# Splitting the scaled inputs on VectorE for the first group, and moving all parts from SBUF to SBUF

## What was changed

VectorE splits group 0's second set with a copy, a subtraction, a copy and a subtraction, each over 750 columns; ScalarE and TensorE no longer do that. For every group the DRAM tensor `split` is gone: each half of the stack is filled by six transfers from `part` in SBUF straight to `stack` in SBUF, each 32 partitions by two sets. For group 0 half 0 is filled ahead of the units and half 1 behind the first four row loads. For the later groups half 0 is filled in units 54 to 59 of the group before, and half 1 in units 0 to 5 of the group itself, one transfer a unit; before, the stores were at unit 46 and both loads at unit 51. ScalarE's first cut of a group now waits for the transfers into the stack instead of the stores to DRAM.

```diff
--- before.py
+++ after.py
@@ -87,6 +87,7 @@
 BANK, PART = 512, SEQ // 2
 REST_AT, BC_AT = (19, 31), 44
 ODD, REP = 2, SEQ + 2
+STACK_DMAS = 6 * 16
 
 
 class Group:
@@ -147,19 +148,18 @@
         rows_in = [sb(f"rows_in{r}", [128, SEQ]) for r in range(ROWS_IN)]
         state = [sb(f"state{r}", [128, SEQ]) for r in range(RING)]
         weighed = [sb(f"weighed{r}", [128, SEQ]) for r in range(PAST)]
-        split = [nc.dram_tensor(f"split{b}", (2, 96, 2, 2, SEQ), BF16, kind="Internal").ap() for b in range(2)]
         dx_rows = [nc.dram_tensor(f"dx_rows{b}", (128, SEQ), F32, kind="Internal").ap() for b in range(2)]
 
         raw_ready, raw_taken, bc_ready, bc_taken = sem("raw_ready"), sem("raw_taken"), sem("bc_ready"), sem("bc_taken")
         soft_step, soft_ready, delta_taken, delta_x_ready = (
             sem(n) for n in ("soft_step", "soft_ready", "delta_taken", "delta_x_ready"))
         rest_ready, cut_ready = [sem(f"rest_ready{t}") for t in range(2)], [sem(f"cut_ready{t}") for t in range(2)]
-        rows_stored, split_stored, stacked = sem("rows_stored"), [sem(f"split_stored{e}") for e in range(2)], [sem(f"stacked{e}") for e in range(2)]
+        rows_stored, stacked = sem("rows_stored"), [sem(f"stacked{e}") for e in range(2)]
         rows_loaded = [sem(f"rows_loaded{r}") for r in range(ROWS_IN)]
         a_exped, a_signed = sem("a_exped"), sem("a_signed")
         delta_ready, decay_ready, spread_ready, dbx_ready, pool_dbx_ready = (
             sem(n) for n in ("delta_ready", "decay_ready", "spread_ready", "dbx_ready", "pool_dbx_ready"))
-        cleared = sem("cleared")
+        cleared, rest_left = sem("cleared"), sem("rest_left")
         scanned, weighed_ready, pairs_added, y_taken = sem("scanned"), sem("weighed_ready"), sem("pairs_added"), sem("y_taken")
 
         def w(gr, a, n):
@@ -191,7 +191,7 @@
         def rests_done(gr, t, n, s):
             if t == 0:
                 return rest_count(gr, n, s) + 1
-            return 2 * gr.parts_before + ((s - 1) * gr.parts + n if gr.i == 0 else 2 * n + s - 1) + 1
+            return 2 * (gr.parts_before - groups[0].parts) + 2 * n + s
 
         def next_on_dve(u):
             return u + 1 if not on_pool(u + 1) else u + 2
@@ -206,21 +206,16 @@
                     sp.dma_start(dx_rows[gr.i % 2][:, 0:gr.width], delta_x[:, 0:gr.width]).then_inc(rows_stored, 16)
                     sp.wait_ge(rows_stored, 16 * (gr.i + 1))
 
-                def store_splits(gr, e):
-                    for t in range(2):
-                        sp.wait_ge(cut_ready[t], 3 * (gr.parts_before + gr.parts))
-                    for h in range(2):
-                        src = part[64 * h + 32 * e:64 * h + 32 * e + 32, :, :, :].rearrange("r s t w -> r s (t w)")
-                        dst = split[gr.i % 2][e, :, h].rearrange("(s r) t w -> r s (t w)", s=3)
-                        sp.dma_start(dst, src).then_inc(split_stored[e], 16)
-
-                def load_stack(gr, e):
-                    sp.wait_ge(split_stored[e], 32 * (gr.i + 1))
-                    if gr.i >= 2:
-                        sp.wait_ge(delta_ready, UNITS * (gr.i - 1))
-                        sp.wait_ge(spread_ready, dve_units(UNITS * (gr.i - 1)))
-                    sp.dma_start(stack[gr.i % 2][e][:, :, :],
-                                 split[gr.i % 2][e].rearrange("q h t w -> q (h t) w")).then_inc(stacked[e], 16)
+                def load_stack(gr, e, m):
+                    h, s = m // 3, m % 3
+                    if m == 0:
+                        for t in range(2):
+                            sp.wait_ge(cut_ready[t], 3 * (gr.parts_before + gr.parts))
+                        if gr.i >= 2:
+                            sp.wait_ge(delta_ready, UNITS * (gr.i - 1))
+                            sp.wait_ge(spread_ready, dve_units(UNITS * (gr.i - 1)))
+                    sp.dma_start(stack[gr.i % 2][e][32 * s:32 * s + 32, 2 * h:2 * h + 2, 0:gr.width],
+                                 part[64 * h + 32 * e:64 * h + 32 * e + 32, s, :, 0:gr.width]).then_inc(stacked[e], 16)
 
                 def load_rows(u):
                     gr, k, h = place(u)
@@ -234,13 +229,13 @@
                                          rows_loaded[n % ROWS_IN], 16)
 
                 store_rows(groups[0])
-                store_splits(groups[0], 0)
-                store_splits(groups[0], 1)
-                load_stack(groups[0], 0)
+                for m in range(6):
+                    load_stack(groups[0], 0, m)
                 for u in range(AHEAD):
                     if on_pool(u):
                         load_rows(u)
-                load_stack(groups[0], 1)
+                for m in range(6):
+                    load_stack(groups[0], 1, m)
                 for u in range(total):
                     j = u % UNITS
                     more = u // UNITS + 1 < last
@@ -252,12 +247,10 @@
                         sp.wait_ge(y_taken, HALF)
                         a, b = PC.loads["first" if j == 8 else "L0"]
                         sp.dma_start(x[0][:, a:b], post_w[:, a:b]).then_inc(early_loaded, 16)
-                    if more and j == 46:
-                        store_splits(groups[u // UNITS + 1], 0)
-                        store_splits(groups[u // UNITS + 1], 1)
-                    if more and j == 51:
-                        load_stack(groups[u // UNITS + 1], 0)
-                        load_stack(groups[u // UNITS + 1], 1)
+                    if u >= UNITS and j < 6:
+                        load_stack(groups[u // UNITS], 1, j)
+                    if more and 54 <= j < 60:
+                        load_stack(groups[u // UNITS + 1], 0, j - 54)
 
             @block.tensor
             def _(pe):
@@ -322,13 +315,13 @@
                     if u >= 2:
                         pe.wait_ge(scanned, u - 1)
                     if u % UNITS in (0, PAIRS):
-                        pe.wait_ge(stacked[u % UNITS // PAIRS], 16 * (gr.i + 1))
+                        pe.wait_ge(stacked[u % UNITS // PAIRS], STACK_DMAS * (gr.i + 1))
                     spread_rows(DECAY[u % 2], gr, k, h, 0).then_inc(delta_ready, 1)
 
                 def spread_dx(u):
                     gr, k, h = place(u)
                     if u % UNITS in (0, 1, PAIRS, PAIRS + 1):
-                        pe.wait_ge(stacked[u % UNITS // PAIRS], 16 * (gr.i + 1))
+                        pe.wait_ge(stacked[u % UNITS // PAIRS], STACK_DMAS * (gr.i + 1))
                     if u:
                         pe.wait_ge(dbx_ready, dve_units(u))
                     spread_rows(SPREAD, gr, k, h, 1).then_inc(spread_ready, 1)
@@ -375,10 +368,9 @@
                         project_bc(groups[0], q, n)
                 for n in range(2):
                     add_delta(groups[0], n)
-                for t in range(2):
-                    for s in (1, 2):
-                        for n in range(2):
-                            take_off(groups[0], t, n, s)
+                for s in (1, 2):
+                    for n in range(2):
+                        take_off(groups[0], 0, n, s)
                 for q in range(2, 4):
                     for n in range(2):
                         project_bc(groups[0], q, n)
@@ -454,8 +446,8 @@
                     else:
                         act.wait_ge(rest_ready[t], rests_done(gr, t, n, s))
                     if gr.i and s + n == 0:
-                        act.wait_ge(split_stored[0], 32 * gr.i)
-                        act.wait_ge(split_stored[1], 32 * gr.i)
+                        act.wait_ge(stacked[0], STACK_DMAS * gr.i)
+                        act.wait_ge(stacked[1], STACK_DMAS * gr.i)
                     part_cols = slice(n * gr.part, (n + 1) * gr.part)
                     source = delta_x[:, part_cols] if t and s == 0 else rest_out(gr, n)
                     act.activation(part[:, s, t, part_cols], source, ACT.Copy).then_inc(cut_ready[t], 1)
@@ -488,12 +480,11 @@
                 for n in range(2):
                     take_delta(groups[0], n)
                     cut(groups[0], 0, n, 0)
-                for t, s in ((0, 1), (0, 2), (1, 0), (1, 1), (1, 2)):
+                for s in (1, 2):
                     for n in range(2):
-                        cut(groups[0], t, n, s)
-                    if t == 0:
-                        take_bc(groups[0], s - 1, 0)
-                        take_bc(groups[0], s - 1, 1)
+                        cut(groups[0], 0, n, s)
+                    take_bc(groups[0], s - 1, 0)
+                    take_bc(groups[0], s - 1, 1)
                 for q in range(2, 4):
                     for n in range(2):
                         take_bc(groups[0], q, n)
@@ -569,8 +560,20 @@
                     dve.tensor_tensor(delta_x[:, 0:gr.width], relu[:, 0:gr.width], x[gr.layer][:, gr.cols],
                                       ALU.mult).then_inc(delta_x_ready, 1)
 
+                def first_cuts(gr):
+                    rest, cols = state[RING - 1][:, 0:gr.width], slice(0, gr.width)
```

(10 more changed lines are left out.)

## What the kernel has to compute

```python
delta = softplus(einsum('blr,er->ble', delta, W_dt) + b_dt)
dA = exp(delta[..., None] * A)                       # 64 channels x 64 states
dBx = (delta * x)[..., None] * Bm[:, :, None, :]
_, hs = associative_scan(combine, (dA, dBx), axis=1) # h = a h + b along the sequence
y = einsum('blen,bln->ble', hs, Cm) + Dp * x
```

## Where the time went without the edit

| | |
|---|---|
| median of 3 runs | 2928.83 us (2925.82 to 2935.7) |
| profiled execution, its own time | 2943.42 us |
| its span | 2940.9 us |
| TensorE busy | 2456.2 us, 84% |
| VectorE busy | 2438.4 us, 83% |
| ScalarE busy | 1516.5 us, 52% |
| GpSimd busy | 1924.3 us, 65% |
| 960 scans on VectorE (two groups) | 904.4 + 616.4 us |
| bytes moved | 210.94 MB, mean 72 GB/s |

### Profiler output for the unedited kernel

How to read it: one execution, slowest core, us unless ns; L and a number is a source line. 1 busy time by engine, 2 the same in 40 slices (tenths; PEclk the granted TensorE clock), 3 DMA queues, 4 the chain that set the end, 5 groups by cost and what they waited for, 6 DMA issues and landing times. The chain is left out here.

```text
span 2940.9 us, 37752 instructions
## 1 busy us (share of the span) xinstructions
PE 2456.2 (84%) x12089; PEld 882.5 (30%) x12089; DVE 2438.4 (83%) x2557; ACT 1516.5 (52%) x3014; POOL 1924.3 (65%) x1455
## 2 busy tenths in 40 slices
PE   6888888888888888888888888877888886889898
PEld 2222222222222222222222222213653434542432
DVE  4999999999999999999999988896745556832555
ACT  4444544544444454555555455544655644555565
POOL 4999999999999999999999988895100001000000
PEclk8999999999999999999999989898878998789999
DMA  4223232323232323233332313422000024200000
GB/s 157 92 87 104 76 109 71 108 74 106 78 103 76 105 74 105 82 117 101 87 107 75 100 53 95 107 69 86 1 1 1 1 62 123 61 1 1 1 1 11
DMA packets 100446, 210.94 MB, mean 72 GB/s; under 512 B 15088, under 2 KB 45808, under 8 KB 99632
## 3 DMA queue, kind: packets, MB, share of 16 engines
q1 hardware_dynamic: 100272, 208.82, 24.2%
HBM read 176.34 MB, written 32.42 MB: 71 GB/s over the span
## 5 line engine op out<-in xcount | busy, mean ns | idle before, releaser
L602 POOL TENSOR_TENSOR ssm_weighed<-ssm_state,ssm_c_rep 128x750 f32<-128x750 f32 (+2 forms) x960 | 1361.2, 1434 | 107.8 <-DVE ssm_state L561 101.6
L509 ACT ACTIVATE work<-work,a_neg 128x750 f32<-128x750 f32 (+3 forms) x960 | 784.2, 817 | 718.9 <-PE work L316 712.3
L316 PE MATMUL work<-ssm_stack,ssm_weights 96*128 96x512 bf16 (+3 forms) x2867 | 731.5, 337 | 325.5 <-DVE ssm_state L561 302.9
L561 DVE TENSOR_TENSOR_SCAN ssm_state<-work,ssm_dbx 128x750 f32<-128x750 f32 (+2 forms) x576 | 904.4, 1596 | 19.9 <-ACT work L511 13.8
L366 PE MATMUL ysum<-ssm_weighed,ssm_weights 128*64 128x375 f32 (+1 forms) x3584 | 809.3, 531 | 0.0
L561 DVE TENSOR_TENSOR_SCAN ssm_state<-work,ssm_pool_dbx 128x750 f32<-128x750 f32 (+2 forms) x384 | 616.4, 1605 | 11.5 <-ACT work L511 9.5
L592 POOL TENSOR_TENSOR ssm_pool_dbx<-ssm_rows_in,ssm_b_rep 128x750 f32<-128x750 f32 (+2 forms) x384 | 547.6, 1426 | 38.0 <-DMA ssm_rows_in<-dx_rows 38.0
L544 DVE TENSOR_TENSOR ssm_dbx<-work,ssm_b_rep 128x750 f32<-128x750 f32 (+2 forms) x576 | 497.5, 864 | 39.8 <-PE work L316 39.4
L316 PEld LDWEIGHTS work<-ssm_stack,ssm_weights 96*128 96x128 bf16 x2867 | 185.4, 99 | 1101.9 <-DVE ssm_state L561 689.1
L366 PEld LDWEIGHTS ysum<-ssm_weighed,ssm_weights 128*64 128x64 f32 x3584 | 182.1, 138 | 286.8 <-issue 256.9
L461 ACT ACTIVATE ssm_part<-ysum 128x375 bf16<-128x375 f32 (+1 forms) x140 | 67.6, 484 | 123.9 <-PE ysum L310 123.9
(11 more groups left out here) (439 smaller groups left out, 2661.1 us busy)
## 6 DMA issues: line engine op xcount, KB each, us to landing
ssm_rows_in<-dx_rows SPq DMA_DIRECT2D x614, 187.5 KB, 3.3
split<-ssm_part SPq DMA_DIRECT2D x60, 281.2 KB, 4.1
ssm_stack<-split SPq DMA_DIRECT2D x30, 562.5 KB, 6.9
ssm_rows_in<-dx_rows SPq DMA_DIRECT2D x52, 187.0 KB, 3.3
ssm_rows_in<-dx_rows SPq DMA_DIRECT2D x102, 93.5 KB, 2.7
skewL<-atL2pad SPq DMA_DIRECT2D x16, 282.0 KB, 3.6
dx_rows<-ssm_delta_x SPq DMA_DIRECT2D x12, 375.0 KB, 2.5
atL2sh<-skewL SPq DMA_DIRECT2D x16, 280.5 KB, 3.1
```

Source lines behind the costliest of these rows:

```text
L316: mm = pe.matmul(work[:, start + a:start + b], selector[:, 128 * (k % 16):128 * (k % 16) + 128], stack[gr.i % 2][k // 16][:, 2 * h + t, a: ...
L509: op = act.activation(later, later, ACT.Exp, scale=a_neg[:, PAIRS * gr.layer + k:PAIRS * gr.layer + k + 1])
L561: dve.tensor_tensor_scan(state[u % RING][:, 0:gr.width], work[:, at:at + gr.width], source[:, 0:gr.width], 0.0, ALU.mult, ALU.add).then_in ...
L602: pool.tensor_tensor(weighed[u % PAST][:, 0:gr.width], state[u % RING][:, 0:gr.width], repeated(c_rep, gr, h), ALU.mult).then_inc(weighed_ ...
```

## Measured

The kernel needs nearly the same time, 0.45% less.

| | before | after |
|---|---|---|
| median, first comparison (6 and 6 runs) | 2929.85 us | 2918.24 us |
| ratio, 95% interval | | 0.9955 [0.994, 0.997] |
| first scan of VectorE starts | 40.42 us | 30.02 us |
| first to last scan starts | 1978.2 us | 1972.7 us |
| last scan to the end | 922.3 us | 913.7 us |

The kernel is 11.6 us faster by the medians. The last five rows are of one execution each; the medians are of all. A scan is VectorE's pass h = a h + b over one unit. The two profiled spans differ by 24.5 us, twice what the medians do. The first stretch holds 10.4 us of it; the other two come to 14.1 us, and there the clock differs as well, as shown further down.

A forecast was written before the change was run, and what follows sets the result against it. The prediction took the serial chain to bound the start and VectorE the rest. Shorter cuts (about 4.5 us) and transfers (5 to 7 instead of 10.4 us) move the first spread 9 us earlier: 2920 us, range 2914 to 2928.

The forecast's parts named there:

- over 0.3%: Whole kernel: faster by over 0.3%, under 2920.0 us, chance 0.5; within 0.3% had 0.46, slower 0.04.
- serial start: Before the first scan: everyone waits on one chain of cuts, DRAM store and stack load; first spread moves 9 us earlier.
- the four VectorE passes end near 21.7 us, which removes 4.5 us: Group 0's cuts: idle VectorE makes the second set in four passes, about 3.8 us at 0.94 us each; removes about 4.5 us.
- six SBUF transfers take 5 to 7 us instead of 10.4: Group 0's stack filling: six SBUF transfers replace four stores and a load, taking 5 to 7 us instead of 10.4.
- The landing term: Group 0's six SBUF transfers: after issue at 0.3 to 0.7 us each, they land in 2.5 to 4 us.
- The C evictions do not cap the gain: Behind ScalarE's first cuts: C evictions, begun at 26.32 us before, move up and end near 24 us, not capping the gain.
- Little to gain, or to lose, in the later groups: The 14 later groups: transfers issued several 2 us units ahead; VectorE's 48.3 us of waits name no transfer.
- The rival: Later groups: twelve small transfers each delay row loads and the needed half, 1 us at 14 changes, giving 2934 us; slower: 0.04.

## Afterwards

### Why the prediction was right, and which of its terms were off

**The forecast held.** It was 2920 us (2914 to 2928), a gain of 9 us, all at the start. Measured: 2918.24 us, ratio 0.9955 [0.994, 0.997], and with the same change measured again 0.9969 [0.9956, 0.9983]. Whether the gain is over 0.3%, which had been given an even chance, is not settled: the first interval ends at that mark, and the second reaches 0.9983. The size in the first comparison, 11.6 us by the medians, was in part luck, since the start brings 10.4 us at most and the repeated comparison gave 9.1 us by its ratio (median 2924.01 us).

**The main cause is the serial start.** VectorE cannot scan until the first group's parts are cut and stacked; that took until 40.42 us and now takes until 30.02, 10.4 us less. The stretch between the first and the last scan, 1978.2 us before, took 1972.7 and 1981.4 us in two profiles of the changed kernel, so no shortening of it can be laid to the change. With the VectorE split alone the first scan moved by 5.5 us (34.94 us), with the SBUF route alone by 5.2 us (35.18 us), together by 10.4. With the whole change in the first group only and the 14 others on the old route, the kernel took 2924.17 us against 2930.48 (0.9981 [0.9963, 0.9998]). With the new route in the 14 others only, it took 2931.17 us (1.0006 [0.9992, 1.0021]): no gain. The milestones of the traces show the cause; the times agree with it, but the 5.6 us gained with the first group only (0.6 to 10.8 us) do not fix its share.

**The step "the four VectorE passes end near 21.7 us, which removes 4.5 us" was sized too long.** They ended at 20.74 us, 5.4 us ahead of the 26.18 us before. Of that, 0.3 us is the earlier product of this execution and 5.1 us the passes. Every pass had been charged at 0.94 us, the time of a product; the two that only convert (float32 in, bfloat16 out) took 0.55 us. The Trainium skill's VectorE: DVE Perf Modes, in The perf-mode tier table (the rule you actually need), gives float32 `tensor_copy` in SBUF the 2x mode and `tensor_tensor` on float32 the 1x mode. The trace agrees with the order, 0.55 against 0.94 us for 750 columns, which is 0.59 of it and not half.

**The step "six SBUF transfers take 5 to 7 us instead of 10.4" held.** They took 5.45 us: issue was 3.79 us for six, and the first spread, TensorE's matmul that repeats the stacked rows, came 1.66 us after the last issue ended. The landing term, 2.5 to 4 us behind all issues, was too long: these six landed a median of 2.1 us after their issue began, which holds the 0.63 us of the issue itself. The Trainium skill's DMA: Bandwidth & Descriptors, in Anatomy of one DMA — SWDGE (gpsimd) path, puts a fixed cost of about 2.0 us on one DMA (fitted there on GpSimd's path) and says that most of it is the receipt of the write. By that page one hop fewer of 576 KB would be an estimated 2.0 + 1.3 = 3.3 us less. The trace, where SyncE issues, shows 5.0 us less, and that decides. Of the 10.42 us, 3.91 passed from the first store's issue to the load's, 2.87 of them in issuing four stores, and 6.51 us from there to the first spread.

**"The C evictions do not cap the gain" held.** These copies of C's rows out of PSUM by ScalarE ended at 22.86 us, and TensorE's last wait before the first spread is still the stack's transfers. With the SBUF route but all cuts on ScalarE, which the evictions follow, it was so too: they ended at 28.73 us and the spread began at 31.75.

**"Little to gain, or to lose, in the later groups" held.** VectorE's five waits between the first group's start and the end of the scans sum to 42.3 and 51.8 us in two profiles of the changed kernel, 48.3 before, and name no transfer. The rival, small transfers delaying each group's start or the row loads, did not occur: row loads still land in 3.3 us, and the sixth transfer of a half was issued 12.7 us ahead of the next group's first scan.

**What stays open.** With the full change and ten extra VectorE passes that put the first scan back to 39.96 us, the kernel took 2926.07 us, ratio 0.9985 [0.997, 1.0], where only the start at work would have given 0.9998. Corrected for the clock of each run (1.27 us for each 0.001 of mean granted clock), it is 4.1 us below before (2.3 to 5.9), and the start accounts for 0.5 us of that. The later groups' route tested by itself gave no gain, and with all cuts left on ScalarE, but the new route in all groups, the kernel gained 3.0 us by the same correction (1.3 to 4.7), though its first scan moved 5.2. These don't fit one cause outside the start, and a contribution of a few microseconds from elsewhere isn't settled.

### What to carry to other kernels

A chain that runs once before the steady state is added to the time in full, however busy the engines are later. Find its links in the first lines of the timeline, use an engine that sits idle there, and leave out a trip through DRAM if the data only changes partition. The same shortening in the 14 groups that hide their transfers behind other work brought nothing that could be measured. When a gain is below half a per cent, read it from a milestone in the trace, not from the difference of two profiled spans, and profile the same kernel twice before a stretch is called shorter.

### What was not expected of the hardware

Runs of one kernel differ with the granted TensorE clock by more than this change brings: 2919.55 us at a mean clock of 0.948, 2943.91 at 0.934. The clock stood at either 1.2 or 2.4 GHz; in the profiled run before it was at 1.2 GHz for 141.9 of the 1978.2 us between first and last scan, after for 102.2 of 1972.7, and in the second profile of the changed kernel for 142.8 of 1981.4. Behind the scans nothing in the program differs, and yet that stretch took 922.3 and 913.7 us. Most of the difference arises in its first part. The windows hold the first 133 us from the last scan's start, before and then after; the columns are busy time (and instructions) of TensorE, its weight loads, VectorE, ScalarE and GpSimd, the granted clock, DMA share and GB/s.

```profile
2018.60:2151.60 133.00, 109.05 (x1062) 78.73 (x1058) 86.42 (x165) 76.00 (x301) 18.67 (x30) 0.79 0.10 40
```

```profile
2002.70:2135.70 133.00, 106.11 (x1123) 76.97 (x1120) 91.01 (x173) 80.57 (x320) 18.89 (x30) 0.85 0.10 40
```

In the profiled runs of all three kernels whose later groups go through DRAM this last stretch took 922.2 to 922.3 us, with a granted clock of 0.79 in its first 133 us; in the five others it took 913.2 to 916.0 us, with 0.84 to 0.85. If the route set that in every run, the kernel with the new route in the later groups only would have been some 9 us faster than before, and it was not (1.0006). Each profile is of one execution, and what makes the clock fall where it does wasn't found.

Six SBUF to SBUF transfers of 93.8 KB each cost SyncE 3.79 us of issue, 0.63 us each, while the single 562.5 KB load from DRAM took 0.32 us to issue. The issue time, not the bytes, is now most of the 5.45 us.
